# The third layer norm's transpose moved from the DMA queue to TensorE, with its gate, in an attention kernel on eight cores

## The chip, the cores and the metric

The kernel runs on all 8 cores of one Trainium2 chip. The metric is the device time, in us, of the slowest core. Each core works alone; nothing is sent between cores.

## The reference

One "macaron" layer over x of 4 sequences x 4096 tokens x 2048 channels, float32:

```python
x = x + 0.5 * ffn(layernorm(x))      # gate -> top 2 of 8 experts, LoRA of rank 16
x = x + attention(layernorm(x))      # 16 heads of 128, rotary, window of 1024 keys
x = x + 0.5 * ffn(layernorm(x))

def ffn(x):
    probs = softmax(x @ gate_w.T)                  # 8 experts
    w, sel = top_k(probs, 2); w = w / sum(w)
    combine = zeros(T, 8).at[sel].add(w)
    h = einsum('td,erd->ter', x, lora_A)           # 8 x 16 = 128 columns
    return einsum('ter,te,eor->to', h, combine, lora_B) * 2.0
```

## The kernel before

Two cores share a sequence. A core of the first role (even cores) owns 18 query tiles of 128 tokens, a core of the second role (odd cores) 14, after 8 tiles of halo. Every engine runs its own list of instructions, written out by hand; semaphores alone tie the lists together, so the order inside each list is the schedule. SP issues the DMA transposes and some loads, POOL the other loads, the stores and the two edge masks.

There are three phases. **Phase A** does the first feed-forward part, the second layer norm, and K and V for all tiles, for all heads. **Phase B1** walks the query tiles for heads 0 to 7: Q projection of the next tile, scores, softmax, and the product with V (AV). **Phase B2** walks them again for heads 8 to 15 and also does the output projection, the third layer norm and the last feed-forward part of earlier tiles. B2 has one slot i for each query tile and four more at the end; a slot has eight steps, `h` 0 to 7, one head each. In slot i TensorE does: scores of tile i, AV of heads 0 to 3 of tile i and 4 to 7 of tile i-1, quarters 1 to 3 of the output projection (`pe_o`) of tile i-2 and quarter 0 of tile i-1, gate, small transpose and first output quarter of tile i-3, and the other three output quarters (`pe_y_b`) of tile i-4. So the third layer norm is at work from slot 3 on.

Step n (8 per tile) of the attention uses one of two score regions of PSUM, banks 0-1 or 2-3 by the parity of n; its ninth, partial block of keys goes to bank 4 and DVE merges it (`copy_predicated`, L836), takes the maximum (L839), and ACT takes Exp (L1092). Scores of n wait until Exp of n-2 has emptied the region. SP then transposes the 128x1024 probabilities by DMA (`sp_p`, L1473), POOL masks two blocks, and AV follows some five steps later. The probabilities have three buffers before the transpose and six behind it.

The third layer norm of a tile: DVE adds the projection quarter to the residual quarter loaded by SP (`sp_u`, L879), takes statistics (L657) and aggregates them at step 6; ACT makes the scale and shift (`act_nm3`) and, at step 0 of the next slot, the normalized tile x3 (`act_ln3`, L1147, 128x2048). SP transposes x3 by DMA in 16 blocks (`sp_t`, L1473). At step 4 TensorE runs the gate (L328, 16 matmuls of 136 columns: 8 gate logits and 128 LoRA columns) into bank 4, ACT copies it to `g_sb` (L1169), and DVE makes the two top weights from it (L695 to L719) and `ch`, the weighted LoRA columns. At step 6 TensorE transposes `ch` against an identity (L337) into bank 4, ACT copies it to `chT` (L949), and the output matmuls (L342) follow. Scores of step 5 wait for the copy of the gate and scores of step 7 for that of `chT`, since their partial block shares bank 4.

Phase A uses the same gate functions for the first feed-forward part, on bank 6.

Of the kernel before, what the change touches and what calls it, by code (L numbers as in the profile page):

```python
# [19 lines left out]
NCH = 16  # L20
# [35 lines left out]
def _host_prepare(x, wq, wk, wv, wo, gate_w, lora_A, lora_B):  # L56
# [54 lines left out]
class Kern:  # L111


    def __init__(self, nc, ctx):
# [350 lines left out]
def edges_read(e, K, R, n):  # L465

    a, h = divmod(n, 8)
    m = masked(R, a) + (h + 1 if tile_of(R, a)[3] else 0)
    if m >= 1:
        e.wait_ge(K.S.a_sel, m)  # L470


def pe_scores(e, K, R, a, h):
# [111 lines left out]

def pe_gate_b(e, K, R, j, n):

    S = K.S
    edges_read(e, K, R, n)
    e.wait_ge(S.t_x3, 16 * (j + 1))  # L590
    e.wait_ge(S.c_ev, R.NT + j)
    pe_gate(e, K, R.NT + j, 4, K.x3T)


def pe_c_b(e, K, R, j, n):
    edges_read(e, K, R, n)
    pe_c(e, K, R.NT + j, 4)
# [1143 lines left out]
```

## Time and profile before

| | |
|---|---|
| time, median of 3 runs | 1818.63 us (1814.41 to 1821.79) |
| profiled execution | 1806.53 us; span of its slowest core (6) 1804.9 us |
| spans of the 8 cores | 1746.9 to 1804.9 us |
| busy on core 6 | TensorE 1381.2 (77%), VectorE 926.0 (51%), ScalarE 641.5 (36%), GpSimd 401.6 us (22%) |
| granted TensorE clock, core 6 | 0.925 of full speed |
| phases on core 6 | A to about 760, B1 to about 1190, B2 to the end |
| 256 KB loads of a residual quarter (`tab<-u_s`) | 72, landing after 4.7 us |
| add of a quarter (L879), statistics (L657) | 0.68 and 0.69 us each |

The busy time of an engine is a mean over all three phases, each with other limits; the rows further down are taken by stretch. Such a row gives the stretch, its length, the busy time of TensorE, of its weight loads, of VectorE, ScalarE and GpSimd, each with its count. In a row of waits the engine and line that stood idle come first, then what ended the wait. A clock of 1.0 is 2.4 GHz, 0.5 is 1.2 GHz; a stretch's clock is the mean over it. "tab", "xu", "work" and "w" are the SBUF areas that hold the buffers, "ps_all" is PSUM.

### The profile page before, as it was taken

The page shows a single profiled execution, that of the slowest core. Times are in us where ns is not written, and L with a number is a line of the kernel's source. Part 1 is how long each engine was busy: PE and PEld are TensorE (multiplying, and loading weights), DVE is VectorE, ACT ScalarE, POOL GpSimd, SP SyncE. Part 2 cuts the span into 40 slices and gives each one's busy share as a digit, 9 for nine tenths or more (in the row PEclk, how much of TensorE's full clock was granted, in tenths as well). Part 3 has the DMA queues.
Part 4 walks back from the last instruction along what each step waited for, and adds up shares of the span by engine and source line. Part 5 has one row for each costly group of instructions (what it writes and reads, how often), then busy time and mean ns, then how long its engine had stood idle before and what let it go on. Part 6 is the DMA issues. An engine that isn't in the chain of part 4 may idle for free.

```text
span 1804.9 us, 29356 instructions; the slowest of 8 cores (1746.9 to 1804.9 us)
## 1 busy us (share of the span) xinstructions
PE 1381.2 (77%) x8168; PEld 708.3 (39%) x8316; DVE 926.0 (51%) x1968; ACT 641.5 (36%) x1351; POOL 401.6 (22%) x789
## 2 busy tenths in 40 slices
PE   0147797998789899598899999737687877777882
PEld 0023343443334344244455455423344434444441
DVE  1534433643554561144567778613465666666663
ACT  1333421111111112334455556523353543444531
POOL 0000121111212211211113434431111222332321
PEclk9978899899889999799999999958899899999996
DMA  9899974898998867757999999997999998999982
GB/s 218 246 266 259 246 163 149 160 178 170 165 176 193 195 173 236 256 103 150 174 182 196 182 193 204 187 227 168 170 177 194 177 187 170 177 201 167 173 181 90
DMA packets 554294, 337.49 MB, mean 187 GB/s; under 512 B 489232, under 2 KB 499472, under 8 KB 546448
## 3 DMA queue, kind: packets, MB, share of 16 engines
q1 hardware_dynamic: 495184, 181.63, 56.0%
q0 software_dynamic: 44160, 124.52, 25.8%
q10 hardware_dynamic: 14784, 29.36, 5.4%
q8 instruction: 76, 1.25, 0.3%
q14 instruction: 90, 0.74, 0.2%
HBM read 154.75 MB, written 83.89 MB: 132 GB/s over the span
## 4 chain that ended last, share of the span: by engine, by line
DMA 36%; SPq 20%; PE 17%; DVE 12%; issue 9%; ACT 5%; POOL 1%; ACTq 1%; DVEq 0%; POOLq 0%
DMA work<-work 20%; SPq L1473 19%; PE ps_all L378 8%; DMA xu<-x_ext 6%; DMA u_s<-xu 4%; DMA xu<-wq 3%; PE ps_all L580 3%; DVE stat L657 3%; DVE nm L839 3%; ACT work L1092 2%; DMA tab<-u_s 2%; PE ps_all L459 2%; PE ps_all L328 2%; PE ps_all L496 1%; DVE work L674 1%
## 5 line engine op out<-in xcount | busy, mean ns | idle before, releaser
L378 PE MATMUL ps_all<-w,work 128*128 128x512 bf16 x2251 | 523.0, 390 | 23.8 <-ACT w L997 21.0
L1092 ACT ACTIVATE work<-ps_all,nm 128x1024 bf16<-128x1024 f32 (+7 forms) x288 | 273.6, 951 | 429.9 <-DVE nm L839 247.9
L839 DVE TENSOR_REDUCE nm<-ps_all 128x1 f32<-128x1024 f32 (+7 forms) x288 | 292.4, 1016 | 126.8 <-PE ps_all L512 109.1
L378 PEld LDWEIGHTS ps_all<-w,work 128*128 128x128 bf16 x2304 | 228.6, 100 | 302.4 <-issue 49.4
L580 PE MATMUL ps_all<-w,work 128*128 128x512 bf16 x1104 | 281.5, 394 | 11.3 <-DMA work<-work 4.9
L459 PE MATMUL ps_all<-w,work 128*128 128x512 bf16 x1109 | 265.6, 383 | 20.8 <-DVE w L819 18.6
L657 DVE BATCH_NORM_STATS2 stat<-xu 128x6 f32<-128x512 f32 x216 | 138.9, 685 | 122.5 <-DMA xu<-x_ext 111.5
L496 PE MATMUL ps_all<-w,work 128*128 128x512 bf16 (+3 forms) x520 | 143.5, 356 | 35.2 <-ACT work L1092 34.7
L535 PE MATMUL ps_all<-w,work 128*128 128x128 bf16 x1856 | 139.5, 224 | 26.4 <-DMA work<-work 13.1
L459 PEld LDWEIGHTS ps_all<-w,work 128*128 128x128 bf16 x1152 | 107.5, 98 | 132.6 <-issue 23.0
L580 PEld LDWEIGHTS ps_all<-w,work 128*128 128x128 bf16 x1152 | 110.9, 101 | 122.9 <-issue 25.1
L1328 POOL TENSOR_TENSOR work<-work,mwt_sb 128x128 bf16<-128x128 bf16 x160 | 69.7, 435 | 365.4 <-DMA work<-work 364.3
L535 PEld LDWEIGHTS ps_all<-w,work 128*128 128x128 bf16 x1856 | 122.7, 100 | 63.5 <-issue 34.6
L328 PE MATMUL ps_all<-gA_sb,work 128*128 128x136 bf16 x576 | 51.0, 256 | 122.0 <-DMA work<-work 122.0
L1211 POOL DMA_DIRECT2D kT_s<-work x72 | 39.9, 556 | 432.4 <-DMA work<-work 422.4
L342 PE MATMUL ps_all<-bs_sb,chT 128*128 128x512 bf16 x140 | 55.8, 426 | 103.8 <-DVE xu L733 87.5
L758 DVE TENSOR_TENSOR work<-work,tab 128x512 bf16<-128x512 bf16 x144 | 62.7, 435 | 107.1 <-ACT work L1082 69.1
L930 ACT ACTIVATE lnv<-mv,eps_sb 128x1 f32<-128x1 f32 x54 | 15.9, 294 | 240.5 <-DVE mv L664 223.2
L328 PEld LDWEIGHTS ps_all<-gA_sb,work 128*128 128x128 bf16 x576 | 45.3, 114 | 134.2 <-issue 130.2
L879 DVE TENSOR_TENSOR xu<-tab,ps_all 128x512 f32<-128x512 f32 x72 | 49.1, 681 | 90.5 <-DMA tab<-u_s 88.7
L967 ACT ACTIVATE work<-ps_all 128x512 bf16<-128x512 f32 x72 | 42.0, 595 | 147.8 <-PE ps_all L378 138.3
L1107 ACT ACTIVATE work<-ps_all,rcp 128x128 bf16<-128x128 f32 x288 | 82.0, 375 | 11.1 <-PE ps_all L538 7.6
(72 smaller groups left out, 1300.8 us busy)
## 6 DMA issues: line engine op xcount, KB each, us to landing
xu<-x_ext SPq DMA_DIRECT2D x18, 1024.0 KB, 6.4
u_s<-xu POOLq DMA_DIRECT2D x18, 1024.0 KB, 6.6
tab<-u_s SPq DMA_DIRECT2D x72, 256.0 KB, 4.7
y<-work POOLq DMA_DIRECT2D x72, 256.0 KB, 4.8
w<-wk ACTq DMA_DIRECT2D x16, 1024.0 KB, 11.6
xu<-wq SPq DMA_DIRECT2D x16, 1024.0 KB, 6.7
w<-wv ACTq DMA_DIRECT2D x12, 1024.0 KB, 9.9
unT_s<-work POOLq DMA_DIRECT2D x18, 512.0 KB, 3.5
```

The lines of the kernel that those rows point to most:

```text
L328: i = e.matmul(K.bank(bank, 0, GAW), xnT[:, c * 128:(c + 1) * 128], K.gA_sb[:, c * GAW:(c + 1) * GAW], start=(c == 0), stop=(c == NCH - 1))
L378: i = e.matmul(K.bank(r % 6), K.unT[t % G][:, c * 128:(c + 1) * 128], K.w(w, qd, c), start=(c == 0), stop=(c == NCH - 1))
L459: m = e.matmul(K.bank(5 + g % 2), K.unTB[i % 2][:, c * 128:(c + 1) * 128], K.w(K.w1, k, c), start=(c == 0), stop=(c == NCH - 1))
L496: x = e.matmul(reg[:, b * 128:(b + r) * 128].rearrange("p (r k) -> p r k", k=128), q, K.ring_k(m, r, h), start=True, stop=True)
L535: x = e.matmul(out, pT[:, b * 128:(b + 1) * 128], K.ring_v(base + kv[b], h), start=(b == 0), stop=(not full and b == len(kv) - 1))
L580: m = e.matmul(K.bank(5 + g % 2), K.oT[i % 2][:, c * 128:(c + 1) * 128], K.w(K.w1, qd, c), start=(c == 0), stop=(c == NCH - 1))
L657: e.bn_stats(K.stat[L % 2][:, 6 * q:6 * q + 6], xu[:, q * 512:(q + 1) * 512]).then_inc(K.S.ln_st, 1)
L839: e.reduce_max(K.nm[:, n % 4:n % 4 + 1], reg[:, 0:128 * len(kv)], axis=AX, negate=True).then_inc(S.a_max, 1)
L1092: e.activation(K.p[n % 3][:, 0:w], K.ps[:, (n % 2) * 1024:(n % 2) * 1024 + w], AF.Exp, bias=K.nm[:, n % 4:n % 4 + 1], accum_out=K.sums[:, ...
L1107: i = e.activation(K.o_sb[quad % 3][:, j * 128:(j + 1) * 128], K.bank(7, j * 128, (j + 1) * 128), AF.Copy, scale=K.rcp[:, c:c + 1])
L1328: e.tensor_tensor(pT[:, 1024:1152], pT[:, 896:1024], K.mwt_sb[:], ALU.mult).then_inc(S.pm, 1)
L1473: e.dma_start_transpose(out=out.rearrange("p (c q) -> p c q", c=nb), in_=in_).then_inc(sem, 16)
```

## The change

- x3 is made two steps earlier: `act_ln3` of tile i-2 follows `act_nm3` at step 6 of slot i.
- TensorE transposes x3 itself, as 16 matmuls against the identity (`pe_x3`): 8 at step 0 and 8 at step 1 of the next slot, each set into the score region that the step does not use. ACT copies each set to `x3T` (`act_x3`, 128x1024) ahead of that step's Exp. The DMA transpose of x3 is gone from SP.
- The gate runs at step 2 and the small transpose of `ch` at the end of step 6, both into the unused score region too, not into bank 4. Scores of steps 1, 2, 3 and 7 wait for the copies out of these regions, and the new matmuls wait for Exp of the step before (`region_free`).
- The quarters of the output projection are cut as 9 and 7 matmuls (before: 10 and 6, and smaller pieces around the gate).
- The gate weights come from Exp of all 8 logits less the largest, on ACT (`act_gex`); DVE masks and sums them in one instruction, takes the reciprocal, and multiplies both into the LoRA columns in one more.
- SP loads each residual quarter one step earlier. POOL loads the first q tile of B2 at step 1 of B1's last slot (before: step 6), and waits of the q and o loads ask only for the stores of their own tile.

```diff
-def edges_read(e, K, R, n):
-    a, h = divmod(n, 8)
-    m = masked(R, a) + (h + 1 if tile_of(R, a)[3] else 0)
-    if m >= 1:
-        e.wait_ge(K.S.a_sel, m)
+def region_free(e, K, R, n):
+    e.wait_ge(K.S.a_exp, min(n, 16 * R.NQ))
+def region(K, n):
+    return K.ps[:, (n % 2) * 1024:(n % 2) * 1024 + 1024]
...
 def pe_scores(e, K, R, a, h):
+    j = a - R.NQ - 3
+    if j >= 0 and h in (1, 2):
+        e.wait_ge(S.x3_ev, 2 * j + h)
+    if j >= 0 and h == 3:
+        e.wait_ge(S.g_cp, j + 1)
+    if j >= 0 and h == 7:
+        e.wait_ge(S.c_ev, R.NT + j + 1)
...
-        if h == 5 and j >= 0:
-            e.wait_ge(S.g_cp, j + 1)
-        if h == 7 and j >= 0:
-            e.wait_ge(S.c_ev, R.NT + j + 1)
...
+def pe_x3(e, K, R, j, x, n):
+    S = K.S
+    e.wait_ge(S.x3_ap, j + 1)
+    region_free(e, K, R, n)
+    for c in range(8):
+        m = e.matmul(region(K, n + 1)[:, c * 128:(c + 1) * 128],
+                     K.x3[:, (8 * x + c) * 128:(8 * x + c + 1) * 128], K.id_sb[:],
+                     start=True, stop=True)
+    m.then_inc(S.x3_mm, 1)
...
 def pe_gate_b(e, K, R, j, n):
-    edges_read(e, K, R, n)
-    e.wait_ge(S.t_x3, 16 * (j + 1))
-    e.wait_ge(S.c_ev, R.NT + j)
-    pe_gate(e, K, R.NT + j, 4, K.x3T)
+    region_free(e, K, R, n)
+    e.wait_ge(S.x3_ev, 2 * j + 2)
+    out = region(K, n + 1)[:, 0:GAW]
...
 def pe_phase_b2(e, K, R):
             if att:
                 pe_scores(e, K, R, a, h)
+            if f3 and h < 2:
+                pe_x3(e, K, R, i - 3, h, n)
+            if f3 and h == 2:
+                pe_gate_b(e, K, R, i - 3, n)
             if y4 and h in (1, 3, 5):
                 pe_y_b(e, K, R, i - 4, h // 2 + 1)
-            if h < 4 and o2:
-                pe_o(e, K, R, i - 2, 1 + h // 2, 10 * (h % 2), 10 + 6 * (h % 2))
-            if h == 4:
-                if o2:
-                    pe_o(e, K, R, i - 2, 3, 0, 4)
-                if f3:
-                    pe_gate_b(e, K, R, i - 3, n)
-                if o2:
-                    pe_o(e, K, R, i - 2, 3, 4, 9)
-            if h == 5 and o2:
-                pe_o(e, K, R, i - 2, 3, 9, 16)
-            if h == 6:
-                if o1:
-                    pe_o(e, K, R, i - 1, 0, 0, 5)
-                if f3:
-                    pe_c_b(e, K, R, i - 3, n)
-                if o1:
-                    pe_o(e, K, R, i - 1, 0, 5, 10)
-            if h == 7 and o1:
-                pe_o(e, K, R, i - 1, 0, 10, 16)
+            if h < 6 and o2:
+                pe_o(e, K, R, i - 2, 1 + h // 2, 9 * (h % 2), 9 + 7 * (h % 2))
+            if h >= 6 and o1:
+                pe_o(e, K, R, i - 1, 0, 10 * (h % 2), 10 + 6 * (h % 2))
+            if h == 6 and f3:
+                pe_c_b(e, K, R, i - 3, n)
...
 def dve_gates(e, K, own, F, lg, hh):
-    e.wait_ge(S.g_ge, F + 1)
-    own.inc(e.tensor_scalar(K.gden[:], K.ge[:], 1.0, None, ALU.add))
-    own.inc(e.reciprocal(K.gw1[:], K.gden[:]))
-    own.inc(e.tensor_mul(K.gw2[:], K.ge[:], K.gw1[:]))
-    own.inc(e.tensor_sub(K.gwd[:], K.gw1[:], K.gw2[:]))
-    own.inc(e.tensor_scalar(K.g8a[:], lg, K.top[:, 1:2], K.gw2[:, 0:1], ALU.is_ge, ALU.mult))
-    own.inc(e.tensor_scalar(K.g8b[:], lg, K.top[:, 0:1], K.gwd[:, 0:1], ALU.is_ge, ALU.mult))
-    own.inc(e.tensor_add(K.comb8[:], K.g8a[:], K.g8b[:]))
+    e.wait_ge(S.g_ex, F + 1)
+    own.inc(e.scalar_tensor_tensor(K.pm8[:], lg, K.top[:, 1:2], K.p8[:], ALU.is_ge, ALU.mult,
+                                   accum_out=K.gden[:, 0:1]))
+    own.inc(e.reciprocal(K.grd[:], K.gden[:]))
...
 def act_phase_b2(e, K, R):
+            if h < 2 and f3:
+                act_x3(e, K, R, i - 3, h, n)
             if att:
                 act_exp(e, K, R, a, h)
-            if h == 0 and f3:
-                act_ln3(e, K, R, i - 3)
+            if h == 2 and f3:
+                e.wait_ge(S.g_mm, R.NT + i - 2)
+                e.activation(K.g_sb[:], region(K, n + 1)[:, 0:GAW], AF.Copy).then_inc(S.g_cp, 1)
...
             if h == 6 and f3:
-                act_c(e, K, R.NT + i - 3, 4)
+                act_c(e, K, R.NT + i - 3, region(K, n + 1)[:, 0:128])
             if h == 6 and o2:
                 act_nm3(e, K, R, i - 2)
+                act_ln3(e, K, R, i - 2)
...
 def pool_phase_b1(e, K, R):
-            if h == 6 and a == R.NQ - 1:
+            if h == 1 and a == R.NQ - 1:
                 pool_qT(e, K, R, 0)
...
 def sp_phase_b2(e, K, R):
-            if h == 1 and f3:
-                e.wait_ge(S.x3_ap, i - 2)
-                if i >= 4:
-                    e.wait_ge(S.g_mm, R.NT + i - 3)
-                sp_t(e, K.x3T, K.x3, NCH, S.t_x3)
-            if h in (1, 3) and o2:
+            if h in (0, 2) and o2:
                 sp_u(e, K, R, i - 2, h // 2 + 2)
-            if h in (5, 7) and o1:
+            if h in (4, 6) and o1:
                 sp_u(e, K, R, i - 1, h // 2 - 2)
```

## Rows read from the trace of the kernel before

**Rows 1.** Spans by core: us from first to last instruction, mean granted TensorE clock.

```profile
core 4: 1795.9 us, clock 0.923
...
core 6: 1804.9 us, clock 0.925
```

**Rows 2.** Busy us (x instructions) by stretch, core 6; clock, DMA share, GB/s.

```profile
973.00:1160.00 187.00, 173.68 (x1267) 97.72 (x1286) 143.04 (x276) 107.41 (x224) 81.68 (x177) 1.00 1.04 192
...
1256.00:1735.00 479.00, 369.24 (x2561) 206.67 (x2604) 301.87 (x572) 215.05 (x464) 122.90 (x267) 0.94 0.97 179
```

**Rows 3.** The same view, core 4, slots 3 to 17 of the second half.

```profile
1268.00:1726.00 458.00, 372.21 (x2601) 206.06 (x2600) 300.89 (x571) 214.72 (x462) 122.65 (x267) 0.93 0.95 187
```

**Rows 4.** TensorE's waits, core 6, 1256 to 1735: total us, times, longest.

```profile
PE ps_all L328 <- DMA work<-work: 61.2, 14, 6.6
PE ps_all L337 <- DVE ps_all L836: 20.7, 10, 2.4
PE ps_all L342 <- DVE xu L879: 10.2, 8, 3.3
PE ps_all L507 <- ACT chT L949: 7.2, 8, 0.9
```

**Rows 5.** TensorE's waits, core 4, 1268 to 1726.

```profile
PE ps_all L328 <- DMA work<-work: 47.8, 15, 6.1
```

**Rows 6.** Instructions in time, core 6, one slot: start, us, engine, line [idle before].

```profile
1440.62 2.08 ACT L1147 ACTIVATE work<-xu,nmr,rstd 128x2048 bf16<-128x2048 f32 x1
...
1443.22 2.32 PE L580 MATMUL ps_all<-w,work 128*128 128x512 bf16 x10
...
1447.46 0.61 PE L535 MATMUL ps_all<-w,work 128*128 128x128 bf16 x8
...
1449.23 0.30 DVE L836 COPY_PREDICATED ps_all<-sel_sb,ps_all 128x128 f32<-128x128 uint8 x1 [0.55 <-PE ps_all L507]
1449.28 1.14 ACT L1107 ACTIVATE work<-ps_all,rcp 128x128 bf16<-128x128 f32 x4
...
1451.00 1.11 ACT L1092 ACTIVATE work<-ps_all,nm 128x1024 bf16<-128x1024 f32 x1 [0.59 <-DVE nm L839]
...
1454.52 1.51 PE L328 MATMUL ps_all<-gA_sb,work 128*128 128x136 bf16 x16 [4.54 <-DMA work<-work]
...
1455.83 2.34 PE L580 MATMUL ps_all<-w,work 128*128 128x512 bf16 x5
...
1465.09 0.22 PE L337 MATMUL ps_all<-id_sb,ch 128*128 128x128 bf16 x1 [1.92 <-DVE ps_all L836]
...
1467.31 0.27 ACT L949 ACTIVATE chT<-ps_all 128x128 bf16<-128x128 f32 x1
```

**Rows 7.** Groups by line, whole span, core 6: count, busy us, mean ns, idle.

```profile
L967 ACT ACTIVATE work<-ps_all 128x512 bf16<-128x512 f32 x72 | 42.0, 595 | 147.8 <-PE ps_all L378 138.3 <-DMA v_s<-work 6.1 <-remote 3.3
...
L709 DVE TENSOR_SCALAR g8a<-g_sb,top,gw 128x8 f32<-128x8 f32 x18 | 5.3, 297 | 0.2 <-issue 0.2
```

**Rows 8.** Chain that ended last, core 6, first phase: start, us, what.

```profile
584.29 5.49 DMA xu<-x_ext
```

**Rows 9.** TensorE's waits, core 6, 1160 to 1256.

```profile
PE ps_all L511 <- DMA work<-qT_s: 10.3, 1, 10.3
```

**Rows 10.** Instructions in time, core 6, the tail.

```profile
1774.38 1.62 SPq L1473 DMA_TRANSPOSE work<-work  x1
...
1778.49 1.97 PE L328 MATMUL ps_all<-gA_sb,work 128*128 128x136 bf16 x16 [6.38 <-DMA work<-work]
```

**Rows 11.** DMA queues, core 6, 973 to 1067: packets, MB, share of 16 engines.

```profile
q1 hardware_dynamic: 47359, 13.63, 86.6%
q0 software_dynamic: 1408, 4.20, 19.8%
```

**Rows 12.** The same view, 1575 to 1673.

```profile
q1 hardware_dynamic: 35776, 11.60, 81.2%
q0 software_dynamic: 1824, 6.03, 24.0%
```

More of the change, by code:

```diff
@@ L583, in pe_o @@
         m.then_inc(S.o_mm, 1)
+def pe_x3(e, K, R, j, x, n):
[7 more added lines that the diff above has]
+    m.then_inc(S.x3_mm, 1)
 def pe_gate_b(e, K, R, j, n):
     S = K.S
-    edges_read(e, K, R, n)
-    e.wait_ge(S.t_x3, 16 * (j + 1))
-    e.wait_ge(S.c_ev, R.NT + j)
-    pe_gate(e, K, R.NT + j, 4, K.x3T)
-def pe_c_b(e, K, R, j, n):
-    edges_read(e, K, R, n)
-    pe_c(e, K, R.NT + j, 4)
+    region_free(e, K, R, n)
+    e.wait_ge(S.x3_ev, 2 * j + 2)
+    out = region(K, n + 1)[:, 0:GAW]
+    for c in range(NCH):
+        i = e.matmul(out, K.x3T[:, c * 128:(c + 1) * 128],
+                     K.gA_sb[:, c * GAW:(c + 1) * GAW], start=(c == 0), stop=(c == NCH - 1))
+    i.then_inc(S.g_mm, 1)
+def pe_c_b(e, K, R, j, n):
+    S = K.S
+    region_free(e, K, R, n)
+    e.wait_ge(S.g_ch, R.NT + j + 1)
+    e.matmul(region(K, n + 1)[:, 0:128], K.ch[:], K.id_sb[:],
+             start=True, stop=True).then_inc(S.c_mm, 1)
 def pe_y_b(e, K, R, j, s):
@@ L716, in dve_gates @@
         e.wait_ge(S.c_mm, F)
[L717 removed]
+    c8 = K.pm8[:]
     cbc = AP(c8.tensor, c8.offset, [list(c8.ap[0]), [1, 8], [0, 16]])
[L719 to L720 removed]
+    e.scalar_tensor_tensor(K.ch[:].rearrange("p (x r) -> p x r", x=8),
+                           hh.rearrange("p (x r) -> p x r", x=8), K.grd[:, 0:1], cbc,
+                           ALU.mult, ALU.mult).then_inc(S.g_ch, 1)
 def dve_gates_a(e, K, own, f):
     e.wait_ge(K.S.g_mm, f + 1)
[L725 removed]
+    dve_top(e, K, own, K.bank(6, 0, 8))
     dve_gates(e, K, own, f, K.bank(6, 0, 8), K.bank(6, 8, GAW))
@@ L913, in dve_phase_b2 @@
                 dve_rcp(e, K, 2 * a)
-            if h == 5 and f3:
-                e.wait_ge(S.g_cp, i - 2)
-                dve_top(e, K, K.g_sb[:, 0:8])
             if h in (1, 3, 5) and y4:
                 dve_y_out(e, K, R, i - 4, h // 2 + 1)
+            if h == 3 and f3:
+                e.wait_ge(S.g_cp, i - 2)
+                dve_top(e, K, own, K.g_sb[:, 0:8])
             if h == 5 and f3:
@@ L934, in act_rstd, with act_gex, act_c @@
                  scale=-0.5).then_inc(S.ln_rstd, 1)
-def act_ge(e, K, F):
+def act_gex(e, K, F, lg):
     S = K.S
     e.wait_ge(S.g_top, F + 1)
-    e.activation(K.ge[:], K.top[:, 0:1], AF.Exp, bias=K.top[:, 1:2],
-                 scale=-1.0).then_inc(S.g_ge, 1)
-def act_c(e, K, F, bank):
+    if F >= 1:
+        e.wait_ge(S.g_ch, F)
+    e.activation(K.p8[:], lg, AF.Exp, bias=K.nt0[:, 0:1]).then_inc(S.g_ex, 1)
+def act_c(e, K, F, src):
     S = K.S
@@ L948, in act_c @@
         e.wait_ge(S.y_mm, 4 * F)
-    e.activation(K.chT[:], K.bank(bank, 256, 384), AF.Copy).then_inc(S.c_ev, 1)
+    e.activation(K.chT[:], src, AF.Copy).then_inc(S.c_ev, 1)
 def act_k(e, K, R, t, qd):
@@ L1145, in act_ln3, with act_x3 @@
     if j >= 1:
-        e.wait_ge(S.t_x3, 16 * j)
+        e.wait_ge(S.x3_mm, 2 * j)
     e.activation(K.x3, K.xu[j % 2][:], AF.Identity, bias=K.nmr[:, 0:1],
                  scale=K.rstd[L % 2][:, 0:1]).then_inc(S.x3_ap, 1)
+def act_x3(e, K, R, j, x, n):
+    S = K.S
+    e.wait_ge(S.x3_mm, 2 * j + x + 1)
+    if j >= 1:
+        e.wait_ge(S.g_mm, R.NT + j)
+    e.activation(K.x3T[:, x * 1024:(x + 1) * 1024], region(K, n + 1), AF.Copy).then_inc(S.x3_ev, 1)
 def act_phase_b2(e, K, R):
@@ L1165, in act_phase_b2 @@
             if h == 4 and f3:
-                e.wait_ge(S.g_mm, R.NT + i - 2)
-                if i >= 4:
-                    e.wait_ge(S.g_ch, R.NT + i - 3)
-                e.activation(K.g_sb[:], K.bank(4, 0, GAW), AF.Copy).then_inc(S.g_cp, 1)
-            if h == 5 and f3:
-                act_ge(e, K, R.NT + i - 3)
+                act_gex(e, K, R.NT + i - 3, K.g_sb[:, 0:8])
             if h == 6 and f3:
-                act_c(e, K, R.NT + i - 3, 4)
+                act_c(e, K, R.NT + i - 3, region(K, n + 1)[:, 0:128])
             if h == 6 and o2:
                 act_nm3(e, K, R, i - 2)
+                act_ln3(e, K, R, i - 2)
             if h == 7 and att:
```

64 lines of the change are left out of this document (27 added, 37 removed).

## The prediction

> **What bounds the kernel now.** I first read the spans by core: the slowest is core 6, core 4 is 9 us behind it, and both run 18 query tiles in each half [rows 1]. Then the busy times by stretch [rows 2]. The first attention half (here 973 to 1160 us) keeps TensorE busy 173.7 of 187 us at full clock. The slots of the second half that also carry the third layer norm (slots 3 to 17, 1256 to 1735 us) keep it busy only 369.2 of 479 us at a granted clock of 0.94. Core 4 does the same slots in 458 us [rows 3].
>
> The waits of TensorE in that stretch name the gap [rows 4, 5]: the third gate (L328) waits for a DMA, 61.2 us on core 6 and 47.8 us on core 4, then the small transpose of `ch` (L337) waits about 20.7 us for DVE, and scores wait 7.2 us for `chT`. One slot in order of time shows why [rows 6]: the layer norm's ACTIVATE (L1147) starts at 1440.62 and ends at 1442.70, its 16-block DMA transpose queues with those of the probabilities, and the gate starts only at 1454.52, after 4.54 us in which TensorE did nothing. The granted clock then is half: the five L580 matmuls behind it take 2.34 us where ten take 2.32 at full clock.
>
> To compare cores I split each stretch. A mean clock of 0.94 over 479 us is 57 us at half speed; at the stretch's busy share of 0.77 that costs 57 x 0.77 / 2 = 22 us. So core 6 has 369 - 22 = 347 us of TensorE work at full clock, 22 us lost to the clock and 110 us idle. Core 4: 64 us at half speed, share 0.81, 26 lost; 372 - 26 = 346 us of work, and 86 us idle. Work is the same on both; the excess is what the change can reach.
>
> **The change part by part.**
> *Gate wait.* The DMA transpose of x3 goes, and with it its wait. The layer norm runs in the slot before, at head 6, so its input is not late. What is late next is the handing over of score regions, below. I count the whole 110 and 86 us of idle time away and then add what remains or is new.
>
> *Transposes on TensorE:* 16 matmuls of 128 columns a slot. Eight 128x128 matmuls of the AV product take 0.61 us from first start to last end, and one alone (L337) 0.22 [rows 6]; (0.61 - 0.22) / 7 is 0.056 us from one to the next. So 16 take 0.9 us at full clock and 1.8 at half. I take the full clock, at which the first half runs. 15 slots: 14 us.
> In the Trainium skill, "VectorE: DVE Perf Modes" (The three transpose paths) puts a 128x128 transpose at 390 ns on TensorE, and "TensorE: Matmul & The Clock Gate" (Part 4) at about 275 ns inside a kernel. By the second of these pages it would be an estimated 4.4 us a slot and 66 us in all; the AV row, of matmuls of the same size, does not agree.
>
> *Two evictions of 128x1024 on ACT.* No row has them. A PSUM copy of 512 columns takes 0.595 us [rows 7], so two of these bound it at 1.2 us; the Exp of 1024 columns takes 1.11 [rows 6]; I take 1.0.
>
> *New waits.* Scores of heads 1, 2, 3 and 7 now wait for ACT to empty the region before them. I follow a full slot from the end of scores 6, at 0, with the durations of [rows 6]. Edge copy, maximum and start of Exp take 1.8, Exp with its accumulator read 1.3: Exp 6 ends at 3.1, the `chT` copy at 3.4. TensorE has finished ten L580 and the small transpose at 2.6, so scores 7 wait 0.8. On DVE the add, statistics and aggregate follow the maximum and end near 3.8 (estimate from 0.7, 0.7 and two short ones); Ln, Exp and Copy take 1.0 more, the layer norm 2.1, Exp 7 1.3: it ends at 8.3. TensorE, with scores 7, six L580, one y matmul, two heads of AV and scores 0, is there at 7.15 and its first transposes wait for Exp 7: 1.2. ACT then does the AV copies (1.14) and the first eviction, to 10.6, and Exp 0, to 11.9. TensorE does the transposes and nine L580 to 10.7, then scores 1 without a wait, and its second transposes wait 0.7 for Exp 0. At head 3 the scores wait for the gate's copy, behind Exp 2: 0.4. Together 3.1 us in a full slot; in the five slots with shorter rows of keys the maximum and Exp are shorter, I take 2. 10 x 3.1 + 5 x 2 = 41 us. Bounds: 0, if the queues shift so that nothing shows, and 1.5 us at each of the four places, 90 us. The Trainium skill's "Perfetto Trace Analysis" (Optimizing Tensor Performance, Matmuls) asks that matmul groups rotate through PSUM banks so that an eviction overlaps the next group; here the next scores need the very banks, which is this wait. With it obeyed, the sum would be without the 41 us.
>
> *Gates in five steps.* The widest gate ops take 0.30 us [rows 7], the one-column ones about half; seven and the product become two and the product, and one negation comes ahead: about 1.1 us shorter (estimate). In slots 3 to 17 this is within the L337 wait, already counted. In the first phase the chain runs through stores and loads of x ([rows 8]: a 5.49 us load), which end after the gates; there it is worth 1 us in all, in the first two tiles (0 to 10).
>
> *Input quarters a head earlier.* TensorE waits 10.2 us for the add that needs them [rows 4]; I leave 3 of these. SP now waits for the add of the quarter before at heads 0, 2, 4, 6. Behind it stands the next transpose of probabilities, whose Exp is a head away: nothing, unless that add itself is late.
>
> *Queues.* SP issues 15 large transposes less; no DMA is added. POOL's load of the first q tile moves from head 6 to head 1 and past the K, V and q stores there; its own wait is for scores of the tile before, long done. TensorE waited 10.3 us for it once [rows 9]. The Exps beside it wait for transposes anyway, so I take 2 us (0 to 10).
>
> *Tail.* The last layer norm's transpose is issued at 1774.38 and the gate starts at 1778.49 [rows 10]. Two half transposes and two evictions take about 0.9 + 2 + gaps: 1 us less; the gate chain 1 less; earlier quarters 2. Together 4 us (0 to 9).
>
> *Sum.* Slots 3 to 17: work 346, transposes 14, new waits 41, quarters 3, clock 5 (the first half loses none at a busy share of 0.93; 0.88 is a little below): 409 us on core 4, 410 on core 6. That is 49 and 69 us less. With 7 us elsewhere core 4 comes to 1795.9 - 56 = 1740 and core 6 to 1804.9 - 76 = 1729. The slowest becomes core 4: 65 us under today's 1804.9. The profiled execution took 1806.5 us, 12 less than the median of 1818.6; taking the 65 off the median gives 1753 us.
>
> **The rivals.**
> *The waits don't show (20%).* The regions come free in time as they do in the first half. Slots at 346 + 14 + 8 = 368 us: 41 less, 1712 us.
>
> *The DMA queues become the bound (15%).* For it: SP's and POOL's queues together hold their engines over 100% of the time in both halves [rows 11, 12]. A full slot is now 32.7 us x 1.05 = 34 us of transfer; 16 of 88 transposed blocks go, up to 16/88 x 0.81 x 32.7 = 4.8 us. At the 1.06 that the first half sustains the slot cannot go under 28 us, against 27.3 by my sum (409 / 15); with landing times stretched I put it at 30. Against it: the first half runs 88 blocks in 23.4 us (eight tiles in 187 us). Ten slots at 30 and five at 27 make 435 us, 26 over the sum: 1779 us.
>
> *TensorE transposes are slow (3%).* Each matmul would pay its full latency, 0.22 us (L337), in place of 0.056: 16 x 0.16 x 15 = 39 us more, 1792. The row of AV matmuls speaks against it. This is the case nearest to the Trainium skill's figure in "TensorE: Matmul & The Clock Gate" (Part 4) that is named above.
>
> *Slower (4%).* ACT's order between heads 6 and 1 closes a ring: layer norm before Exp 7, Exp 7 before the transposes, their eviction before Exp 0. The removed idle and clock loss on core 4 is 112 / 15 = 7.5 us a slot, less 0.9 for the transposes. If Ln is held by DVE's add so that the ring costs more than 7 us a slot, the kernel is slower. At 8 us it is 15 x 1 to 15 us more: about 1830. Against it: my walk gives 3.1, and the ring's ACT work is some 11 us against 10 of TensorE.
>
> *No change (3%):* the same ring at about 6 to 7 us, 1810 to 1826.
>
> **How the numbers follow.** My forecast (new waits of 1.5 to 4 us a slot) has 55%: 1735 to 1770, predicted 1753. The range 1715 to 1790 adds most of the hidden-wait and DMA cases and leaves out the fast end and the cases around no change. About 0.5% (9 us) is what can be told from none. Faster 0.93, same 0.03, slower 0.04.
>
> **What would show it.** Right: L328's DMA wait is gone, slots 3 to 17 take 400 to 420 us on every core with 18 tiles, the granted clock there is 0.98 or more, core 4 rather than 6 is slowest, and TensorE waits for ACT's Exp (transposes) and evictions (scores), some 40 us. The transposes' line is near 14 us. Wrong: TensorE waiting for transposes of probabilities (DMA), Exp waiting for p buffers, or the clock staying at 0.93.

## The result and the profile after

The changed kernel takes 1758.14 us (median of 4 runs, 1750.5 to 1770.53) against 1818.32 (4 runs, 1814.41 to 1821.79): 0.9676 of the time, 95% interval 0.9612 to 0.974, or 60 us less. The forecast was 1753 in a range of 1715 to 1790. The profiled execution took 1762.41 us, with a span of 1760.9, which is 44 us under the 1804.9 of the profiled execution before.

First the spans by core, as in [rows 1]:

```profile
core 2: 1760.9 us, clock 0.932
...
core 4: 1733.1 us, clock 0.945
...
core 6: 1736.2 us, clock 0.941
```

The slowest core is now 2, neither of the two that I followed. "Slots 3 to 17" below means, as in [rows 2, 3], the time from the start of the first Exp of slot 3 to the end of the last Exp of slot 17, read from the timeline. On cores 0, 2, 4 and 6, which have 18 tiles, it was 457.4, 462.7, 458.2 and 478.6 us (mean 464.2) and is 408.3, 418.5, 409.1 and 406.7 (mean 410.7). The same view by stretch as [rows 2, 3], core 4, then core 6, then core 2:

```profile
1254.00:1663.00 409.00, 363.19 (x2840) 209.11 (x2838) 291.00 (x526) 242.16 (x491) 123.84 (x270) 1.00 0.97 191
```

```profile
1261.00:1667.00 406.00, 358.65 (x2791) 209.06 (x2837) 290.31 (x525) 241.40 (x489) 123.68 (x270) 1.00 0.97 192
```

```profile
1272.00:1690.00 418.00, 369.67 (x2841) 211.16 (x2839) 290.75 (x525) 242.03 (x490) 124.17 (x270) 0.98 0.97 186
```

Beside the lengths the granted clock, third from the end, is what to read: 1.00 on cores 4 and 6, where [rows 3] and [rows 2] had 0.93 and 0.94. On core 4 TensorE is busy 363 us and idle 46 (core 6's row has 49 matmuls fewer on record, so its busy time may be too low). The DMA share hardly moved (0.97). TensorE's waits in that stretch of core 6, in place of [rows 4]:

```profile
PE ps_all L592 <- ACT work L1096: 19.5, 15, 1.5
PE ps_all L501 <- ACT chT L953: 15.8, 15, 1.6
PE ps_all L501 <- ACT g_sb L1181: 5.4, 10, 0.8
PE ps_all L580 <- issue: 2.9, 8, 0.4
```

The gate's wait for a DMA, 61.2 us, has gone, and so has the 20.7 of the small transpose. What stands there is the handing over of score regions: the first transposes (L592) wait for Exp of step 7, scores 7 (L501) for `chT`, scores 3 for the gate's copy, 40.7 us together. One slot of core 2 in order of time shows all three (compare [rows 6]):

```profile
1479.36 0.22 PE L614 MATMUL ps_all<-id_sb,ch 128*128 128x128 bf16 x1
...
1480.73 0.27 ACT L953 ACTIVATE chT<-ps_all 128x128 bf16<-128x128 f32 x1
...
1481.14 0.59 PE L501 MATMUL ps_all<-w,work 128*128 128x512 bf16 x2 [1.56 <-ACT chT L953]
...
1482.76 2.09 ACT L1151 ACTIVATE work<-xu,nmr,rstd 128x2048 bf16<-128x2048 f32 x1
...
1486.10 0.61 PE L592 MATMUL ps_all<-id_sb,work 128*128 128x128 bf16 x8 [1.31 <-ACT work L1096]
...
1486.85 1.04 ACT L1161 ACTIVATE work<-ps_all 128x1024 bf16<-128x1024 f32 x1
...
1489.14 0.61 PE L592 MATMUL ps_all<-id_sb,work 128*128 128x128 bf16 x8
...
1496.37 0.59 PE L501 MATMUL ps_all<-w,work 128*128 128x512 bf16 x2 [0.52 <-ACT g_sb L1181]
```

The second set of transposes, at 1489.14, shows no wait. A part of core 2's ten further microseconds lies in one place, in the same view:

```profile
1508.39 0.69 DVE L746 TENSOR_TENSOR work<-xu,ps_all 128x512 f32<-128x512 f32 x1 [3.51 <-DMA y<-work]
1508.58 1.11 ACT L1096 ACTIVATE work<-ps_all,nm 128x1024 bf16<-128x1024 f32 x1 [4.34 <-DMA work<-work]
...
1509.43 2.95 PE L580 MATMUL ps_all<-w,work 128*128 128x512 bf16 x9 [3.24 <-DVE work L746]
```

There an output store and a transpose of probabilities land late, TensorE stands for 3.24 us, and the nine matmuls after it take 2.95 us where nine take 2.11 elsewhere: the granted clock is at half from 1510.5 to 1517.4. So DMA still bites on this core: in its slots VectorE waits 10.2 us in 4 places for output stores, and ScalarE 13.8 us in 5 places for transposes.

One view of before the prediction did not read. VectorE's waits, core 6, 1256 to 1735:

```profile
DVE xu L879 <- DMA tab<-u_s: 79.3, 22, 7.3
```

The add of the residual quarter waited 79.3 us for its load. In the changed kernel the group of that line on core 2 (count, busy, mean ns, idle before) waits 0.2:

```profile
L882 DVE TENSOR_TENSOR xu<-tab,ps_all 128x512 f32<-128x512 f32 x60 | 40.6, 677 | 0.4 <-DVE work L746 0.2 <-DMA tab<-u_s 0.2
```

### The profile page after: what moved, and what is told of

Same layout as the page of the kernel before. It is cut to its first block, busy times and chain, and to the rows that moved or that the text cites. A ratio compares the mean times of both kernels' runs of the same rounds, so it can differ in the third digit from the quotient of the medians.

```text
span 1760.9 us, 30062 instructions; the slowest of 8 cores (1701.4 to 1760.9 us)
## 1 busy us (share of the span) xinstructions
PE 1400.2 (80%) x8604; PEld 720.0 (41%) x8604; DVE 902.1 (51%) x1860; ACT 675.1 (38%) x1387; POOL 399.9 (23%) x789
## 4 chain that ended last, share of the span: by engine, by line
DMA 31%; PE 26%; SPq 18%; DVE 9%; issue 8%; ACT 5%; POOL 1%; ACTq 1%; DVEq 0%; POOLq 0%
SPq L1488 17%; DMA work<-work 16%; PE ps_all L375 8%; PE ps_all L580 8%; DMA xu<-x_ext 6%; DMA u_s<-xu 5%; DMA xu<-wq 3%; DVE stat L664 3%; PE ps_all L535 3%; ACT work L1096 2%; PE ps_all L501 2%; PE ps_all L456 2%; DVE nm L842 2%; DMA y<-work 1%; PE ps_all L592 1%
## 5 line engine op out<-in xcount | busy, mean ns | idle before, releaser
L375 PE MATMUL ps_all<-w,work 128*128 128x512 bf16 x2304 | 532.3, 392 | 20.5 <-ACT w L1001 20.5
L375 PEld LDWEIGHTS ps_all<-w,work 128*128 128x128 bf16 x2304 | 230.5, 101 | 306.1 <-issue 56.4
L456 PE MATMUL ps_all<-w,work 128*128 128x512 bf16 x1152 | 274.6, 383 | 21.2 <-DVE w L822 21.2
L580 PE MATMUL ps_all<-w,work 128*128 128x512 bf16 x1152 | 280.2, 387 | 11.1 <-DMA work<-work 5.7
L501 PE MATMUL ps_all<-w,work 128*128 128x512 bf16 (+3 forms) x520 | 141.4, 351 | 59.6 <-ACT work L1096 38.5
L535 PE MATMUL ps_all<-w,work 128*128 128x128 bf16 x1856 | 140.3, 224 | 30.5 <-POOL work L1344 13.3
L456 PEld LDWEIGHTS ps_all<-w,work 128*128 128x128 bf16 x1152 | 107.9, 99 | 136.0 <-issue 26.9
L580 PEld LDWEIGHTS ps_all<-w,work 128*128 128x128 bf16 x1152 | 110.5, 99 | 128.6 <-issue 21.5
L535 PEld LDWEIGHTS ps_all<-w,work 128*128 128x128 bf16 x1856 | 122.7, 100 | 68.4 <-issue 39.3
L839 DVE COPY_PREDICATED ps_all<-sel_sb,ps_all 128x128 f32<-128x128 uint8 x160 | 46.5, 291 | 89.6 <-PE ps_all L507 89.3
L501 PEld LDWEIGHTS ps_all<-w,work 128*128 128x128 bf16 x520 | 44.3, 99 | 105.1 <-issue 85.1
```

Of the source, the lines that this page charges most:

```text
L375: i = e.matmul(K.bank(r % 6), K.unT[t % G][:, c * 128:(c + 1) * 128], K.w(w, qd, c), start=(c == 0), stop=(c == NCH - 1))
L456: m = e.matmul(K.bank(5 + g % 2), K.unTB[i % 2][:, c * 128:(c + 1) * 128], K.w(K.w1, k, c), start=(c == 0), stop=(c == NCH - 1))
L501: x = e.matmul(reg[:, b * 128:(b + r) * 128].rearrange("p (r k) -> p r k", k=128), q, K.ring_k(m, r, h), start=True, stop=True)
L535: x = e.matmul(out, pT[:, b * 128:(b + 1) * 128], K.ring_v(base + kv[b], h), start=(b == 0), stop=(not full and b == len(kv) - 1))
L580: m = e.matmul(K.bank(5 + g % 2), K.oT[i % 2][:, c * 128:(c + 1) * 128], K.w(K.w1, qd, c), start=(c == 0), stop=(c == NCH - 1))
```

## The experiments

All twelve run with a stand-in for the DMA transposes: each is replaced by a plain DMA copy from SP, with the same source tile, destination, length and semaphore, that repeats the first block of the source. What is left out is the transposing by DMA itself; TensorE's transposes of x3, where a kernel has them, stay. "Light" copies move pieces of 256 bytes, "heavy" ones of 128.

```python
def sp_t(e, out, in_, nb, sem):          # light; heavy: 0:64, c=2*nb, [[0, 2*nb], [1, 64]]
    one = in_[:, 0:128]
    src = AP(one.tensor, one.offset, [list(one.ap[0]), [0, nb], [1, 128]])
    e.dma_start(out=out.rearrange("p (c q) -> p c q", c=nb), in_=src).then_inc(sem, 16)
```

Each kernel ran once, so I compare the slots 3 to 17 on the four cores with 18 tiles, light with light and heavy with heavy. The kernel before with its DMA transposes, run once beside each group of these runs, took 1791.15 to 1815.5 us, so I read nothing into a few us between two rows. The whole time shortens in earlier phases too and isn't used.

| kernel | copies | slots 3 to 17, cores 0, 2, 4, 6 | mean | whole |
|---|---|---|---|---|
| before (s0_before) | light | 410.5, 408.5, 407.0, 411.3 | 409.3 | 1652.88 |
| after (s1_after) | light | 406.5, 407.6, 408.4, 406.7 | 407.3 | 1645.28 |
| after, order changed (s3_hidden) | light | 398.9, 399.1, 399.3, 399.2 | 399.1 | 1639.95 |
| after, gates in seven steps (s4_seven) | light | 430.1, 430.6, 429.4, 427.4 | 429.4 | 1684.84 |
| after, transposes twice (s6_twice) | light | 420.0, 420.4, 419.2, 419.7 | 419.8 | 1672.13 |
| before (h0_before) | heavy | 466.1, 473.7, 475.5, 471.5 | 471.7 | 1757.95 |
| after (h1_after) | heavy | 406.4, 406.7, 408.8, 409.6 | 407.9 | 1687.10 |
| before, x3 earlier (h2_earlier) | heavy | 482.9, 478.4, 478.3, 474.9 | 478.6 | 1774.31 |
| before, x3 and quarters earlier (h8_earlier_both) | heavy | 454.4, 448.5, 459.7, 465.5 | 457.0 | 1755.82 |
| after, quarters at the old steps (h5_quarters) | heavy | 422.1, 420.3, 419.5, 422.3 | 421.1 | 1708.74 |
| after, half of x3's traffic back (h7_ghost) | heavy | 422.6, 416.8, 422.3, 424.0 | 421.4 | 1701.17 |
| after, order changed (h3_hidden) | heavy | 418.4, 403.9, 405.9, 409.8 | 409.5 | 1709.86 |

**Is the gain the load on SP's queue and the DMA engines?** Both kernels, with light and with heavy copies.

> The kernel before with every DMA transpose replaced by a plain DMA copy of the same size, in pieces of 256 bytes, from the first block of 128 columns to all blocks (nothing is transposed, so the values differ). It is to serve as a stand-in on which single parts can be undone. If the queue alone makes x3 late, the third gate waits for this copy as well, 2 us a slot or more, and slots 3 to 17 take 440 us or more on the cores with 18 tiles. If the transposing itself is what makes it slow, the copies land sooner than the 4.9 us of the transposes, the gate waits under 1 us, and the slots take under 420 us.

> The changed kernel with the same plain copies in place of its DMA transposes. If its slots are bound by TensorE's work and the three waits for ScalarE, as I hold, slots 3 to 17 take 400 to 418 us (407 to 418 with the transposes) and the three waits stay at 35 to 42 us, whatever the copies cost. If the DMA queues hold it, the slots shift by more than 10 us from that.

> The kernel before with every DMA transpose replaced by a plain copy as in the first stand-in, but in pieces of 128 bytes, so with twice as many pieces. The DMA transposes held SP for 1.72 us each and a 256-byte piece took 25.7 ns; the first copies took 0.77 us and 18.2 ns, and the gate's wait fell from 61 to 13 us. If load on SP and on the DMA engines is what made x3 late, doubling the pieces brings the wait back: 30 us or more, slots 3 to 17 at 430 to 480 us on the cores with 18 tiles. If it is something that only a transpose does, the wait stays under 20 us and the slots under 420 us.

> The changed kernel on the second stand-in (plain copies in 128-byte pieces for the DMA transposes; on it the kernel before had the gate's wait of 60 us back and slots 3 to 17 of 466 to 475 us on the cores with 18 tiles). Theory (TensorE's work and the three waits for ScalarE bind the slots): 405 to 420 us, waits of 19, 16 and 5 us. Rival (the DMA queues bind): over 430 us, with waits for copies of the probabilities.

With light copies the kernel before loses almost all of its excess: 409 us without any other change. TensorE's waits, core 0, 1173 to 1583:

```profile
PE ps_all L337 <- DVE ps_all L836: 21.4, 10, 2.6
PE ps_all L328 <- DMA work<-work: 13.2, 7, 3.2
```

With heavy ones it is back at 472, close to the 464 of the real kernel, with the same rows as [rows 4]; core 6, 1214 to 1686, the stretch and then the waits:

```profile
1214.00:1686.00 472.00, 370.50 (x2604) 205.94 (x2602) 301.07 (x571) 215.43 (x465) 123.02 (x267) 0.95 0.95 182
```

```profile
PE ps_all L328 <- DMA work<-work: 60.2, 15, 5.9
```

The changed kernel doesn't care: 407 with light, 408 with heavy copies, 411 in reality. Its stretch with light copies, core 0, has a DMA share (last but one) of 0.77 instead of 0.97 and the same length:

```profile
1169.00:1575.00 406.00, 358.67 (x2791) 209.11 (x2837) 290.31 (x526) 241.58 (x489) 124.17 (x270) 1.00 0.77 192
```

So the load is the cause in the kernel before, and the changed kernel's slots aren't bound by DMA. On light copies the change gains 2 us in these slots, in reality 54: nearly all of its gain is relief from that load. In these slots the heavy stand-in is a fair copy of both kernels; in B1 it isn't: from first to last Exp that phase takes 379 to 386 us in h0_before and 407 to 415 us with DMA transposes.

**Would moving x3 and the quarters earlier do, without TensorE?** First x3 alone.

```diff
-            if h == 0 and f3:
-                act_ln3(e, K, R, i - 3)
...
                 act_nm3(e, K, R, i - 2)
+                act_ln3(e, K, R, i - 2)
...
-            if h == 1 and f3:
-                e.wait_ge(S.x3_ap, i - 2)
-                if i >= 4:
-                    e.wait_ge(S.g_mm, R.NT + i - 3)
+            if h == 7 and o2:
+                e.wait_ge(S.x3_ap, i - 1)
+                if i >= 3:
+                    e.wait_ge(S.g_mm, R.NT + i - 2)
                 sp_t(e, K.x3T, K.x3, NCH, S.t_x3)
```

> The kernel before on the second stand-in with one thing moved: x3 is made at step 6 of the slot before and its DMA copy is issued at step 7 there; gate at step 4 and bank 4 as before, gates in seven steps. Theory 1 (16 more blocks on the queue are late wherever they stand, or make others late): the gate, the adds or the AV products still wait 30 us or more, slots 3 to 17 take 435 us or more. Theory 2 (x3 was late by its place only: 11.8 us from the layer norm to the gate, against some 14.6 us of matmuls from step 7 to step 4): the gate waits under 10 us, the slots take 395 to 420 us, and TensorE's transposes are not what the gain needs.

The gate's wait went, and nothing was gained: 478.6 us, 7 more. Core 6, 1214 to 1688, TensorE's waits and then VectorE's:

```profile
PE ps_all L342 <- DVE xu L879: 59.5, 15, 6.3
PE ps_all L337 <- DVE ps_all L836: 18.5, 10, 2.1
```

```profile
DVE xu L879 <- DMA tab<-u_s: 69.4, 18, 6.7
```

The quarters land late, the add is late, and the output matmuls (L342) wait for it. That lateness isn't new. With x3 at its old place the same rows on this core (h0_before, 1214 to 1686) are:

```profile
PE ps_all L342 <- DVE xu L879: 6.5, 7, 2.2
```

```profile
DVE xu L879 <- DMA tab<-u_s: 82.6, 21, 7.1
```

The add waited even longer there, but next to the gate's wait of 60.2 us little of it reached TensorE; with the gate's wait gone it does. Then the quarters a step earlier as well, as in the change:

```diff
-            if h in (1, 3) and o2:
+            if h in (0, 2) and o2:
                 sp_u(e, K, R, i - 2, h // 2 + 2)
-            if h in (5, 7) and o1:
+            if h in (4, 6) and o1:
                 sp_u(e, K, R, i - 1, h // 2 - 2)
```

> The kernel before with both of the change's moves in time but x3 still on SP's DMA queue: x3 is made at step 6 and sent at step 7, and the residual quarters are loaded one step earlier (heavy stand-in for the transposes, compared with 466 to 476 us for the slots 3 to 17 of the stand-in of before, 407 to 410 of the changed kernel, 475 to 483 with x3 alone moved). Theory, that x3 must leave the queue: the quarters wait less (under 30 us of the 69), but the load stays and shows at another place (transposes of probabilities, the small transpose); slots 440 to 475, the clock under 0.97. Rival, that the two moves in time are what the change gains by and TensorE isn't needed: slots 405 to 425, the clock 0.98 or more.

457.0 us: 15 less than before, 49 more than the changed kernel. The quarters still wait, against what I expected, and the transposes of probabilities are late as well. Core 6, 1217 to 1683, VectorE, ScalarE and TensorE:

```profile
DVE xu L879 <- DMA tab<-u_s: 60.8, 15, 6.3
```

```profile
ACT work L1092 <- DMA work<-work: 135.2, 45, 6.5
```

```profile
PE ps_all L507 <- ACT g_sb L1167: 38.0, 10, 5.4
```

Exp waits 135 us for its buffers (0.5 us on this core in h0_before), the gate's copy stands behind Exp on ScalarE, and scores wait for that copy. In each of the three orders tried something on the queue is late; of what was run, only x3 off the queue ends it. Not all of the 49 us are the queue's, though: this version also lacks the shorter gates and the new places of the gate and the small transpose. Seven-step gates alone cost the changed kernel 22 us (next part, on light copies), which leaves some 27 (estimate). Another engine's DMA queue for x3 was not tried.

**What is each part worth inside the new order?** Three parts undone, one at a time. The seven-step gates (`dve_gates`, `dve_top` and the Exp of one column as before):

> The changed kernel on the first stand-in, with the gates in seven steps again, in phase A and in the second half. Theory (hidden): slots 3 to 17 within 5 us of 406.5 to 408.4 us, the wait for the copy of chT up to 1 us a slot longer; phase A within 5 us. Rival (the shorter gates are part of the gain): 1.1 us a tile in both places, 15 us or more in the slots.

My expectation was wrong: 22 us. Core 0, 1179 to 1609; then three stretches of one slot, and the same slot in order of time:

```profile
PE ps_all L504 <- ACT chT L959: 32.9, 15, 3.1
```

```profile
1415.00:1420.00 5.00, 4.01 (x34) 2.26 (x32) 4.20 (x13) 1.21 (x2) 1.79 (x5) 1.00 0.96 218
1420.00:1425.00 5.00, 3.35 (x10) 1.34 (x11) 3.29 (x7) 3.89 (x7) 2.50 (x6) 0.69 0.64 172
1425.00:1430.00 5.00, 4.86 (x43) 2.87 (x41) 3.39 (x5) 4.65 (x10) 0.61 (x2) 0.97 0.57 150
```

```profile
1418.15 0.29 DVE L729 TENSOR_TENSOR ch<-g_sb,comb 128x128 bf16<-128x128 f32 x1 [0.17 <-DVE comb L723]
1418.36 0.29 DVE L846 COPY_PREDICATED ps_all<-sel_sb,ps_all 128x128 f32<-128x128 uint8 x1
...
1418.79 0.22 PE L617 MATMUL ps_all<-id_sb,ch 128*128 128x128 bf16 x1
...
1420.13 1.11 ACT L1102 ACTIVATE work<-ps_all,nm 128x1024 bf16<-128x1024 f32 x1 [3.29 <-DVE nm L849]
...
1421.23 0.27 ACT L959 ACTIVATE chT<-ps_all 128x128 bf16<-128x128 f32 x1
```

It isn't the small transpose (L617) that is late: it ends 2.2 us before the copy of `chT` starts. The gates, now longer, stand on VectorE ahead of the merge (L846) and maximum of step 6, Exp 6 waits 3.29 us for that maximum, and the copy stands behind Exp 6 on ScalarE. In the mean of the 15 slots ScalarE stands 3.1 us before Exp 6 on this core, 1.9 in the unaltered kernel.

The wait for `chT` grew from 15.7 (core 0 of the unaltered kernel on light copies) to 32.9, 1.15 us a slot, and behind the longer stall the clock goes down: here scores 7 waited 2.64 us to 1421.65, and the granted clock of that stretch is 0.69. The six projection matmuls behind that wait take 2.77 us, where six take 1.46 after a wait of 1.56 in the slot of the changed kernel. By the records of the granted clock 27 to 34 us of the slots ran at half clock on the four cores, and 0 to 3.4 without the edit. Phase A, up to the first Exp of B1, took 731 to 754 us and without the edit 729 to 743; the mean is 8 us longer, but the cores of one run differ by more, so this doesn't tell.

The quarters at the old steps (the second diff above, backwards):

> The changed kernel on the second stand-in, with the residual quarters loaded at the old steps (1, 3, 5, 7). Theory (the earlier loads are worth little once x3 is off SP's queue): slots 3 to 17 up to 6 us over those of the changed kernel on the same stand-in. Rival: 10 us or more over them, TensorE's y matmuls waiting for the adds.

Wrong too: 13 us. Core 0, 1213 to 1635, stretch and VectorE:

```profile
1213.00:1635.00 422.00, 366.37 (x2795) 211.93 (x2841) 290.55 (x526) 242.42 (x490) 122.56 (x267) 0.98 0.91 185
```

```profile
DVE xu L882 <- DMA tab<-u_s: 7.3, 6, 2.7
```

Six late quarters, 7.3 us, make the layer norm and so Exp 7 late: the wait of L592 is 26.7 us where the unaltered kernel has 19.5 on this core, ScalarE's wait for the variance ahead of the layer norm is 16.0 us in place of 8.3, and the clock falls to 0.98. This core's slots are 15.7 us longer: 7 of them are that wait of L592, and 15.6 us at half clock make some 7 more (estimate, 15.6 x 0.87 / 2).

Half of x3's traffic put back: SP copies 8 of the 16 blocks of x3 at step 1 to places that nobody reads, and the next x3 is written only when they are copied (that wait is left out of the diff; ScalarE shows none for it).

```diff
+            if h == 1 and 0 <= i - 3 < R.NQ:
+                e.wait_ge(S.x3_ap, i - 2)
+                if i >= 4:
+                    e.wait_ge(S.t_x3, 32 * (i - 3))
+                sp_t(e, K.ghost[0], K.x3[:, 0:768], 6, S.t_x3)
+                sp_t(e, K.ghost[1], K.x3[:, 768:1024], 2, S.t_x3)
```

> The changed kernel on the second stand-in, with half of x3's DMA traffic put back: at step 1 SP also copies 8 blocks of x3 to places that nobody reads. Theory (the freed queue gives nothing beyond the gate's wait): slots 3 to 17 within 4 us of the changed kernel on the same stand-in. Rival (the relief of SP and the DMA engines is itself a part of the gain): 10 us or more longer, with waits for copies of the probabilities or for quarters.

13.5 us, again more than I expected. ScalarE's waits, core 0, 1209 to 1631:

```profile
ACT work L1097 <- DMA work<-work: 39.1, 15, 4.5
```

Exp waits 39.1 us for the copies of probabilities, where the unaltered kernel on heavy copies waits 0.2 on this core; `chT`, behind Exp on ScalarE, is late by it, and scores wait 29.1 us for it in place of 15.5.

**What do the transposes cost?** Each set of 8 matmuls is given twice, into the same places.

```diff
-    for c in range(8):
+    for c in list(range(8)) * 2:
```

> The changed kernel on the first stand-in, with each set of eight transposes on TensorE issued twice. Theory (0.056 us each, TensorE is the bound): 16 more a slot, 0.9 us, slots 3 to 17 longer by 12 to 16 us, at 419 to 424 us. Rival 1 (each pays its full latency of 0.22 us): 50 us longer or more. Rival 2 (they stand in a wait, ScalarE's queue is the bound): longer by the delay of the evictions alone, under 7 us.

12.5 us for 240 more matmuls, 0.052 us each; the clock stays at 1.00 and L592's wait, 19.5 us, is unchanged. The prediction had 0.056 and 14 us.

**Are the 41 us of handover a matter of order?** The first transposes six L580 later, the small transpose six L580 sooner, and the copies of gate and `chT` ahead of the Exp of their step. The second set of transposes stays where it was, in both runs. The two comments in the diff stand for the calls:

```diff
-            if f3 and h < 2:
+            if f3 and h == 1:
                 pe_x3(e, K, R, i - 3, h, n)
...
+            if h == 0:   # pe_o 0..6, pe_x3, pe_o 6..9
+            if h == 6:   # pe_o 0..4, pe_c_b, pe_o 4..10
...
+            if h == 6 and f3:
+                act_c(e, K, R.NT + i - 3, region(K, n + 1)[:, 0:128])
             if att:
                 act_exp(e, K, R, a, h)
```

> The changed kernel on the first stand-in (256-byte copies for the DMA transposes; its slots 3 to 17 took 406.5 to 408.4 us with them) with three places reordered: at step 0 six projection matmuls go ahead of the first transposes; at step 2 the gate's copy goes ahead of Exp on ScalarE; at step 6 the small transpose comes after four projection matmuls and its copy ahead of Exp. Theory (the three waits of 19.5, 15.7 and 5.4 us are TensorE time that only the order costs): together they fall below 8 us and slots 3 to 17 take 370 to 382 us. Rival (ScalarE's queue between steps 6 and 1 sets the pace): the waits come back as waits of scores or transposes for Exp, slots 395 us or more.

> The changed kernel with the order that hides handovers (transposes of both halves one projection piece later, the copies of gate and ch ahead of Exp), now on the heavy stand-in, 407 to 410 us for the slots 3 to 17 without it. Theory, that DMA isn't the bound of the changed kernel and the order is worth about 8 us as on the light stand-in: 398 to 403. Rival, that a queue nearer to the real load takes the gain back: 405 to 412, with waits for DMA in place of those for the copies.

With light copies it gains 8 us, not the 25 to 37 that I expected, and with heavy copies nothing (409.5 against 407.9). The waits for the copies go and come back elsewhere. TensorE on heavy copies, core 2, 1208 to 1612:

```profile
PE ps_all L592 <- ACT work L1108: 16.4, 28, 1.2
PE ps_all L501 <- ACT work L1173: 10.8, 15, 1.0
PE ps_all L580 <- DVE work L758: 6.9, 11, 1.2
PE ps_all L580 <- DMA work<-work: 4.2, 3, 2.7
```

Both sets of transposes now wait for Exp, scores wait for the eviction of x3 (L1173), and the projection waits for DMA: 4.2 us here, 13.1 on core 0, whose slots are the longest. This version isn't better than the changed kernel as far as the heavy stand-in tells.

## Why the prediction came out

*Main step, right.* The gate waited for its transposed input because of the load on the DMA queue; without it that wait goes, and nearly all of the half clock (48 to 61 us of the slots before, 13.3 on core 2 and none on the others after). Core 4's slots were to take 409 us and took 409.1, core 6's 410 and took 406.7: 49 and 72 us less, forecast 49 and 69. The work on core 4, 363 us, is 3 more than the 346 + 14 of the sum, the idle 46 is 2 more than its 41 + 3, and the 5 for the clock did not come. That these cancel to 0.1 us is luck.

*New waits, right in sum, not in parts.* In a full slot I had 0.8 for `chT`, 1.2 and 0.7 for the two sets of transposes, 0.4 for the gate's copy. Measured, core 6: 15.8 / 15 = 1.05, 19.5 / 15 = 1.3, none, 5.4 / 10 = 0.54. The 0.7 was wrong because I added ScalarE's durations end to end: from 1485.85 on its AV copies, the eviction and Exp 0 with its accumulator read took 3.1 us, to 1488.99, where I had 3.6. The first two waits are there in all 15 slots, which happens to make up for it: 40.7 us against 41.

*Transposes, right:* 12.5 to 14 us. The sign "the transposes' line is near 14 us" was badly put: L592 is busy for 18.0 us in core 2's slots, since the last matmul of each set counts with its whole 0.22. The Trainium skill gives 275 and 390 ns a transpose in "TensorE: Matmul & The Clock Gate" (Part 4, there for a matmul in transpose mode) and "VectorE: DVE Perf Modes" (The three transpose paths). This kernel's are ordinary matmuls against the identity, and one more of them costs 0.052 us; the transpose mode was not run.

*Gates, wrong.* "Within the L337 wait, already counted" was true only of the old order. In the new one the gates stand on VectorE ahead of the maximum of step 6, and with it of Exp 6, the copy of `chT` and scores 7, and seven steps would cost 22 us. On core 0, 23.6 us longer, TensorE waits 17 more for `chT` and 5 less before the first transposes; 28.2 us at half clock make some 12 more (estimate, 28.2 x 0.87 / 2). I gave the edit nothing without naming its cover in the new order. The total wasn't hurt, since the change has the five steps: my 0.8 for `chT` had silently assumed them.

*Quarters, mis-sized.* I took 7 of a 10.2 us wait of TensorE. Inside the new order they are worth 13 (heavy copies), since a late add delays layer norm and Exp 7; read on VectorE before, the wait was 79.3 us, most of it next to the gate's.

*Queues, wrong as a side term.* "SP issues 15 large transposes less" was listed without a price in the slots. Half of that traffic costs 13.5 us (heavy copies). The DMA rival (15%) failed all the same: the changed kernel's slots are the same at a DMA share of 0.77.

*Elsewhere, wrong.* I took 7 us off. Span less slots 3 to 17 is 1329.0 us before and 1333.8 after in the mean of the four cores (range 1320 to 1338 and 1324 to 1342). Phase A is 779.7 and 784.0, B1 411.1 and 413.0, and from there to slot 3 it is 68.5 and 66.9: only POOL's earlier load can be seen, with 1.6 of the 2 us. From the last Exp to the end it is 68.9 to 70.1 before and 68.8 to 70.4 after, so the 4 us of the tail didn't come; in the tail of core 2 TensorE waits 6.5 us for the layer norm in place of the DMA [rows 10]. That core 2 is the slowest has two reasons: its slots began at 1272, core 4's at 1254 (11 of these 18 us are phase A and 6 B1; why is open), and with stalls such as the one of 3.24 us these took 9 longer. So the sign "core 4 rather than 6 is slowest" failed, and in the profiled executions the slowest core gained 44 us, not 65: core 4 came to 1733.1 (forecast 1740), core 2 to 1760.9. The four runs after spread over 20 us; that their median lies 5 us from 1753 is in part luck.

*Rivals.* "The waits don't show" failed, and the one other order that was run didn't bring it about (399 us with light copies, not 368). The Trainium skill's "Perfetto Trace Analysis" (Optimizing Tensor Performance, Matmuls) asks for rotating banks; the 41 us are what its absence costs at most; a third score region was not tried. "Slower" and "no change" needed a ring of 6 us or more a slot; the three waits come to 2.7, and with seven-step gates to 52.8 / 15 = 3.5 (core 0). Seven-step gates, late quarters and half the traffic each add 13 to 22 us; two of them together were not run.

*Left open:* none of the single parts was run with DMA transposes in it; that their prices hold there rests on the heavy stand-in, which repeats both kernels' slots within 8 and 3 us. Whether SP's issuing or the 16 engines' time holds the loads up was not told apart: from light to heavy copies both rise, SP's time for one (mean in the slots) from 0.71 to 1.21 us, where a transpose takes 1.74.

## What to carry to other kernels

When one engine's wait names a DMA, read the other engines' waits for the same queue too: here the quarters' add waited 79 us and only part of that showed on TensorE. Moving the large transfer earlier on the full queue moved the stall to other loads, or brought to light one that was there; taking it off the queue removed it. An edit that is hidden before a change must be given its cover again in the new order. A stall can cost more than its length: behind those of 2.64 and 3.24 us here the clock went to half.

## What was not expected of the hardware

The DMA queue of SP on core 6 of the kernel before, 1256 to 1735, then the light stand-in, core 0, 1173 to 1583 (packets, MB, share of 16 engines):

```profile
q1 hardware_dynamic: 172000, 56.22, 74.6%
```

```profile
q1 hardware_dynamic: 169360, 56.21, 61.6%
```

The heavy stand-in, core 6, 1214 to 1686:

```profile
q1 hardware_dynamic: 326347, 56.07, 74.1%
```

The same bytes in about as many packets hold the 16 engines 0.746 x 479 = 357 us with transposes and 0.616 x 410 = 253 us with plain copies; in twice as many packets the plain copies hold them 0.741 x 472 = 350 us. The median packet of 256 bytes takes 18 ns in both of the first two; the mean is 26.9 ns with transposes and 18.1 without. The Trainium skill's "Advanced Engine Details and Errata" (X-Bar Transpose (TRN2)) says that transpose DMAs on this chip are as fast as regular ones. Against copies in packets of the same size the total doesn't agree, though these copies read one block again and again.

TensorE's granted clock stayed at 1.00 on core 4 of the changed kernel, with 46 us idle in waits of at most 1.7 us. With seven-step gates (light copies, core 0) TensorE is as busy, 375 of 430 us against 363 of 409, but stands once a slot for up to 3.1 us, and the mean clock is 0.97.
